# A graph stack of four layers: the gates' order of turns and buffers, and the start and evictions of the attention sums

## The edit

In the gates, `aT` has three buffers in place of two, `centre` follows a turn sooner, the first matmul of the candidate moves from `gates` into `candidate`, and TensorE's and ScalarE's parts stand in another order. In the gather half, row transposes stand ahead of the products on TensorE and `keep_values` comes a turn sooner. The first batch is united at the end of the gather half. In the sum half the exponential's table is loaded first, and a batch's sums are made, evicted and scattered from the last tile to the first in pieces of one, two and four tiles.

```diff
+PIECES = ((6, TB), (4, 6), (0, 4))
...
-        hT, z, z_part = ph.sb("hT", [P, R, GW]), ph.sb("z", [P, H, GW]), ph.sb("z_part", [P, H, GW])
-        aT, r, t = (ph.sb(n, [P, 2, GW]) for n in ("aT", "r", "t"))
+        aT, hT, z, z_part = ph.sb("aT", [P, H, GW]), ph.sb("hT", [P, R, GW]), ph.sb("z", [P, H, GW]), ph.sb("z_part", [P, H, GW])
+        r, t = (ph.sb(n, [P, 2, GW]) for n in ("r", "t"))
...
-                        (centre, 7), ring=R)
+                        (centre, 6), ring=R)
...
+            def candidate(g, s, k, back):
                 if back >= 2:
                     pe.wait_ge(cand_ready, g - 1)
-                pe.matmul(psC[:, s % 2, :], W["h"][:, 1, :], aT[:, s % 2, :], start=True, stop=False).then_inc(gated, 1)
-
-            def candidate(g, s, k, back):
+                pe.matmul(psC[:, s % 2, :], W["h"][:, 1, :], aT[:, s % H, :], start=True, stop=False)
                 pe.wait_ge(reset, g + 1)
...
-            over_groups(pe, NG, (spread.turn(pe), 1), (gates, 2), (candidate, 3), (place_sums, 1), (turn_back, 5), ring=R)
+            over_groups(pe, NG, (spread.turn(pe), 1), (gates, 2), (turn_back, 5), (place_sums, 1), (candidate, 3), ring=R)
...
-                if back >= 2:
-                    act.wait_ge(gated, g - 1)
-                nc.scalar.activation(aT[:, s % 2, :], psA[:, :], ACT.Copy).then_inc(aT_ready, 1)
+                if back >= H:
+                    act.wait_ge(cand, g - H + 1)
+                nc.scalar.activation(aT[:, s % H, :], psA[:, :], ACT.Copy).then_inc(aT_ready, 1)
...
-            over_groups(act, NG, (squash_z, 3), (bend, 4), (store, 6), (spread.keep_rows(nc, act), 1), (squash_r, 2), (sums_out, 1),
-                        (above_mean, 7), ring=R)
+            over_groups(act, NG, (squash_z, 3), (bend, 4), (store, 6), (spread.keep_rows(nc, act), 1), (above_mean, 7),
+                        (squash_r, 2), (sums_out, 1), ring=R)
...
                 over_groups(dve, EG, mark, choose, note, (note_spread, 1))
+                dve.wait_ge(keys_in, 32)
+                unites = Chain(dve, united, UNITE_STEPS, passed)
+                unites.start(0)
+                unite(nc, sh, unites, first_eq, first_row, key[:, 0:TB], keyf[:, 0], count, way[:, 0], junk)
                 dve.wait_ge(rooted, 1)
...
-                over_groups(pe, EG, look, (multiply, 2), turn_marks, (turn, 1))
+                over_groups(pe, EG, look, (turn, 1), (multiply, 2), turn_marks)
...
-                over_groups(act, EG, (keep_values, 3), *find.scalar_parts(nc, act), (transposed, 1))
+                over_groups(act, EG, (transposed, 1), (keep_values, 2), *find.scalar_parts(nc, act))
...
-                    batch_sums(pe, lambda j: psS[:, s % 2, j * D:(j + 1) * D], eq[:, s % 2], msg[:, s]).then_inc(summed, 1)
+                    for n, (low, high) in enumerate(PIECES):
+                        for a in range(high - 1, low - 1, -1):
+                            for b in range(a, TB):
+                                at = block_at(b, b) + a * P
+                                i = pe.matmul(psS[:, s % 2, n, (a - low) * D:(a - low + 1) * D], eq[s % 2][:, at:at + P],
+                                              msg[:, s, b, :], start=b == a, stop=b == TB - 1)
+                        i.then_inc(summed, 1)
...
+                nc.scalar.activation(warm[:, :], sh.eps[:, :], ACT.Exp).then_inc(warmed, 1)
...
-                    nc.scalar.activation(sums[:, s, :], psS[:, s % 2, 0:TB * D], ACT.Copy).then_inc(sums_ready, 1)
+                    for n, (low, high) in enumerate(PIECES):
+                        act.wait_ge(summed, len(PIECES) * g + n + 1)
+                        nc.scalar.activation(sums[:, s, low * D:high * D], psS[:, s % 2, n, 0:(high - low) * D], ACT.Copy
+                                             ).then_inc(sums_ready, 1)
...
-                    pool.wait_ge(sums_ready, g + 1)
-                    wait_apart(pool, msg_ready, 2 * (g + 1), passed)
+                    pool.wait_ge(msg_ready, 2 * (g + 1))
                     if back:
                         wait_apart(pool, landed, g * 16 * TB, passed)
-                    for j in range(TB):
+                    for j in range(TB - 1, -1, -1):
+                        for n, (low, high) in enumerate(PIECES):
+                            if j == high - 1:
+                                wait_apart(pool, sums_ready, len(PIECES) * g + n + 1, passed)
```

More of the change, by code:

```diff
@@ L244, in unite @@
     chain.done(nc.vector.scalar_tensor_tensor(way, count[:, :], 0.0, way, ALU.is_gt, ALU.mult))
[L247 to L254, removed]
 class Lookup:
@@ L2011, in gated_nodes @@
         z_in, r_in, z_ready, r_ready = (ph.sem(n) for n in ("z_in", "r_in", "z_ready", "r_ready"))
-        reset, gated, cand, cand_ready = (ph.sem(n) for n in ("reset", "gated", "candidate", "candidate_ready"))
+        reset, cand, cand_ready = (ph.sem(n) for n in ("reset", "candidate", "candidate_ready"))
         mixing, back_turned, added = ph.sem("mixing"), ph.sem("back_turned"), ph.sem("added")
@@ L2165, in gates @@
                 pe.matmul(psR[:, :], W["r"][:, 0, :], hT[:, s, :], start=True, stop=False)
-                pe.matmul(psR[:, :], W["r"][:, 1, :], aT[:, s % 2, :], start=False, stop=True).then_inc(r_in, 1)
+                pe.matmul(psR[:, :], W["r"][:, 1, :], aT[:, s % H, :], start=False, stop=True).then_inc(r_in, 1)
                 if back:
                     pe.wait_ge(z_summed, g)
-                pe.matmul(psZ[:, :], W["z"][:, 1, :], aT[:, s % 2, :], start=True, stop=True).then_inc(z_in, 1)
+                pe.matmul(psZ[:, :], W["z"][:, 1, :], aT[:, s % H, :], start=True, stop=True).then_inc(z_in, 1)
+            def candidate(g, s, k, back):
                 if back >= 2:
                     pe.wait_ge(cand_ready, g - 1)
-                pe.matmul(psC[:, s % 2, :], W["h"][:, 1, :], aT[:, s % 2, :], start=True, stop=False).then_inc(gated, 1)
-            def candidate(g, s, k, back):
+                pe.matmul(psC[:, s % 2, :], W["h"][:, 1, :], aT[:, s % H, :], start=True, stop=False)
                 pe.wait_ge(reset, g + 1)
@@ L2240, in attend @@
         weight, spread = keep.sb("weight", [P, EG * T]), keep.sb("spread", [P, EG * T])
+        NB = ET // TB
+        flat = src_rows.rearrange("g (o w) -> o (g w)", o=1)
+        key, first_row = keep.sb("keys", [P, ET], I32), keep.sb("first_key_row", [P, BW], I32)
+        first_eq, junk = keep.sb("first_eq", [P, block_at(TB, TB)]), keep.sb("junk", [P, block_at(TB, TB)])
+        keyf, count, way = keep.sb("keyf", [P, R, TB]), keep.sb("count", [P, TB]), keep.sb("way", [P, R, TB])
+        keys_in, united = keep.sem("keys_in"), keep.sem("unite_steps")
         with ExitStack() as inner:
@@ L2265, in _ @@
                 find.load(sp)
+                sp.dma_start(key[:, :], sources).then_inc(keys_in, 16)
+                sp.dma_start(first_row[:, :], flat[:, 0:BW].to_broadcast([P, BW])).then_inc(keys_in, 16)
                 def load(g, s, k, back):
@@ L2356, in attend @@
             ph = Phase(sh, tag + "sum_", inner)
-            NB = ET // TB
             tiles = values[:, :, :].rearrange("p g (j d) -> p (g j) d", j=T)
-            key, row = ph.sb("keys", [P, ET], I32), ph.sb("key_row", [P, R, BW], I32)
+            row = ph.sb("key_row", [P, R, BW], I32)
             msg, sums = ph.sb("msg", [P, R, TB, D]), ph.sb("sums", [P, R, TB * D])
-            eq, junk = ph.sb("eq", [P, 2, block_at(TB, TB)]), ph.sb("junk", [P, block_at(TB, TB)])
-            keyf, count, way = ph.sb("keyf", [P, R, TB]), ph.sb("count", [P, TB]), ph.sb("way", [P, R, TB])
+            eq = [first_eq, ph.sb("second_eq", [P, block_at(TB, TB)])]
             to = ph.sb("to", [P, R, TB], I32)
-            psS = ph.ps("psS", [P, 2, 2 * GW])
-            keys_in, loaded = ph.sem("keys_in"), [ph.sem(f"key_row_in{s}") for s in range(R)]
-            united, msg_ready, summed = ph.sem("unite_steps"), ph.sem("msg_ready"), ph.sem("summed")
+            psS = ph.ps("psS", [P, 2, len(PIECES), GW])
+            loaded = [ph.sem(f"key_row_in{s}") for s in range(R)]
+            msg_ready, summed = ph.sem("msg_ready"), ph.sem("summed")
             sums_ready, landed = ph.sem("sums_ready"), ph.sem("scatters_landed")
@@ L2370, in attend @@
                 "top", "all_top", "minus_top", "total", "all_total", "inverse"))
+            warm, warmed = ph.sb("warm", [P, 1]), ph.sem("exp_warmed")
             pad_in, steps, weight_set = ph.sem("outside_in"), ph.sem("steps"), ph.sem("weight_set")
@@ L2376, in _ @@
                 sp.dma_start(pad[:, :], outside).then_inc(pad_in, 16)
-                sp.dma_start(key[:, :], sources).then_inc(keys_in, 16)
-                flat = src_rows.rearrange("g (o w) -> o (g w)", o=1)
                 def load(g, s, k, back):
@@ L2393, in _ @@
                 nc.vector.reduce_max(top[:, :], logit[:, :], AX_X).then_inc(steps, 1)
-                dve.wait_ge(keys_in, 16)
                 def weights(g, s, k, back):
```

(19 more changed lines are left out.)

## The program it belongs to

```python
# third layer: agg is the sum of edge messages at each node
hx = jnp.concatenate([node_feats, agg], axis=-1)
z = jax.nn.sigmoid(hx @ W_z + b_z)
r = jax.nn.sigmoid(hx @ W_r + b_r)
h_tilde = jnp.tanh(jnp.concatenate([r * node_feats, agg], axis=-1) @ W_h + b_h)
return (1.0 - z) * node_feats + z * h_tilde
...
# fourth layer, on h = relu(layernorm(x))
h = x @ W
h_src = h[src]
h_dst = h[dst]
edge_e = h_src @ a[:d_out] + h_dst @ a[d_out:]
attention = jax.nn.softmax(edge_e, axis=0)
msgs = attention[:, None] * h_dst
out = jax.ops.segment_sum(msgs, src, num_segments=n_nodes)
```

## Baseline

| what | value |
|---|---|
| median of three runs | 4420.47 us (4417.97 to 4423.18) |
| the profiled execution, its span | 4419.1 us, 4416.9 us |
| busy over the span: PE, DVE, ACT, POOL | 78%, 70%, 46%, 60% |
| gates, steady state: start of one z addition (L2067) to the next | 3399.42 to 3407.26 us |
| gather half: last gather ends, square root on ACT ends | 3909.3 us, 3921.3 us |
| sum half: table load of ACT ahead of the exponential | 1.28 us |
| sum half: 196 indirect DMAs (L2463) | 329.3 us busy, 146.8 us idle before them |
| of that idle: landing of the batch before, issue, the first message | 68.7, 62.0, 16.0 us |

### Profiler output for the unedited kernel

The page is one execution under the profiler, slowest core; times in us unless marked ns, Lnnn a source line. Parts: engine busy times, 40 slices in busy tenths (PEclk is TensorE's granted clock), DMA queues, the critical chain, the costliest instruction groups (busy, mean ns, idle before and its releaser), DMA issues. The chain is left out here.

```text
span 4416.9 us, 85622 instructions
## 1 busy us (share of the span) xinstructions
PE 3447.0 (78%) x18076; PEld 2395.4 (54%) x18076; DVE 3110.5 (70%) x11417; ACT 2028.6 (46%) x4453; POOL 2648.3 (60%) x3536
## 2 busy tenths in 40 slices
PE   4666476999899899777896999888888877965552
PEld 2332233888677799633684555554444445655542
DVE  8776676888554577667676888668888886676552
ACT  5776233888544333233334888755555552320000
POOL 0565575222376466677456777566666666747766
PEclk9898798999999999899997999999999998987776
DMA  0342112455599799611695666455555552224433
GB/s 16 98 89 63 46 51 65 156 162 164 183 327 323 258 316 317 226 51 51 234 336 171 207 212 211 172 179 183 184 183 183 183 179 56 53 65 59 55 51 28
DMA packets 453631, 679.02 MB, mean 154 GB/s; under 512 B 117182, under 2 KB 198376, under 8 KB 453430
## 3 DMA queue, kind: packets, MB, share of 16 engines
q1 hardware_dynamic: 324952, 484.08, 34.1%
q0 software_dynamic: 72128, 91.02, 9.9%
q10 hardware_dynamic: 56448, 102.79, 6.3%
HBM read 430.98 MB, written 246.63 MB: 153 GB/s over the span
## 5 line engine op out<-in xcount | busy, mean ns | idle before, releaser
L1136 POOL COPY nodes_cut<-sums_by_node 128x128 f32 x1568 | 478.0, 347 | 498.8 <-PE nodes_psK L1147 397.4
L1040 PE MATMUL edges_psS<-edges_own,edges_x 128*128 128x512 f32 (+3 forms) x1176 | 389.4, 480 | 199.5 <-issue 126.4
L1040 PEld LDWEIGHTS edges_psS<-edges_own,edges_x 128*128 128x128 f32 x1176 | 231.9, 207 | 415.4 <-issue 351.2
L1846 POOL DMA_INDIRECT edges_x<-x,edges_ends x392 | 375.1, 957 | 135.0 <-issue 111.3
L2463 POOL DMA_INDIRECT out<-attend_sum_sums,attend_sum_to x196 | 329.3, 1680 | 146.8 <-DMA out<-attend_sum_sums,attend_sum_to 68.7
L253 PE MATMUL attend_sum_psS<-attend_sum_msg,attend_sum_eq 128*128 128x128 f32 x1568 | 233.7, 323 | 206.5 <-DVE attend_sum_msg L2418 206.5
L253 PEld LDWEIGHTS attend_sum_psS<-attend_sum_msg,attend_sum_eq 128*128 128x128 f32 x1568 | 228.4, 237 | 211.8 <-DVE attend_sum_msg L2418 165.4
L707 POOL DMA_INDIRECT sorted_records<-spread_records,spread_to x196 | 192.4, 982 | 240.6 <-DVE spread_to L640 183.9
L1161 PE MATMUL nodes_psP<-nodes_sum_rows,nodes_place 128*128 128x128 f32 x2352 | 332.1, 284 | 0.0
L1156 ACT ACTIVATE nodes_sum_rows<-nodes_psK 128x512 f32<-128x512 f32 x392 | 232.9, 594 | 188.0 <-PE nodes_psK L1147 178.9
L1161 PEld LDWEIGHTS nodes_psP<-nodes_sum_rows,nodes_place 128*128 128x128 f32 x2352 | 286.6, 192 | 31.1 <-issue 21.1
(11 more groups left out here) (299 smaller groups left out, 9624.9 us busy)
## 6 DMA issues: line engine op xcount, KB each, us to landing
nodes_rank_row<-rank_rows SPq DMA_DIRECT2D x392, 128.0 KB
rows_turned<-edges_node_hT SPq DMA_DIRECT2D x98, 512.0 KB
nodes_hT<-rows_turned SPq DMA_DIRECT2D x196, 256.0 KB, 4.5
x<-nodes_new ACTq DMA_DIRECT2D x196, 256.0 KB, 4.7
above_rows<-nodes_above_mean SPq DMA_DIRECT2D x98, 260.0 KB, 4.3
h<-nodes_h ACTq DMA_DIRECT2D x98, 256.0 KB, 3.0
edges_node_x<-h SPq DMA_DIRECT2D x98, 256.0 KB, 4.5
near_rows<-edges_node_near SPq DMA_DIRECT2D x98, 256.0 KB
```

Of the source, the lines that this page charges most:

```text
L1040: i = pe.matmul(psS[:, s % 2, 0:w], x[:, s, j, :], own[:, s % 2, j, 0:w], start=j == T - 1, stop=j == 0)
L1136: i = nc.gpsimd.tensor_copy(self.cut[:, s % 2, j * P:(j + 1) * P], self.so.sums[:, bass.ds(at, P)])
L1846: pool.indirect_dma_start(x[:, s, j, :], None, table, at).then_inc(gathered[s], 16)
```

## Measured

Run time went down by 1.3%.

| | before | after |
|---|---|---|
| median | 4421.83 us (4417.97 to 4424.49, 4 runs) | 4364.91 us (4361.28 to 4369.64, 4 runs) |
| ratio, 95% interval | 1 | 0.9873 (0.9855 to 0.989) |
| profiled execution, its span | 4419.1 us, 4416.9 us | 4369.6 us, 4367.6 us |
| gates: first to last aggregation of the means | 2904.3 to 3647.3: 743.0 us | 2903.0 to 3582.8: 679.8 us |
| gather half: first gather to the square root | 3662.0 to 3920.8: 258.8 us | 3597.4 to 3879.1: 281.7 us |

The kernel is 57 us faster, 1.3%. The two profiled executions are 49.3 us apart in span: the gates give 63.2 us, the start of the sums 10.5 us, the gather half takes 22.9 us back, the scatters 2.2 us; what is left over, 0.7 us of gain, lies between and around these stages.

A forecast was written before the change was run, and what follows sets the result against it. The prediction took a store loop to bound the gates, GpSimd the gather half (TensorE after the change), and scatters the later batches. It summed 4420 - 15 + 12 - 13 + 4 = 4408 us, range 4374 to 4432.

The forecast's parts named there:

- What bounds the gates: Gates: a 7.84 us turn is a loop through the above_mean store, with 0.79 us of VectorE idle before the aggregation.
- the wait for above_mean on VectorE: Gates: removing this 0.55 us a turn only lengthens VectorE's wait for the store.
- which should get some 0.15 us shorter: Gates: tanh comes over 1 us earlier, GpSimd's products no longer overlap the reset product; 15 us off over 98 turns.
- The gather half: Gather half: the stall for turned marks grows from 0.4 to about 0.8 us, making TensorE the limit; 12 us on.
- strongest way to a slower kernel: Gates win nothing and the gather half's stall grows 0.6 us in each of 49 groups, 29 us: 4440 us.
- The start of the sums: Sum half's start: early unite saves 3.7 us, the table 1.3, a one-block first piece about 8.3; 13 us off.
- early unite: Before the sum half: saves 3.7 us; its 7.9 us hides in VectorE's 9.5 us of idle before the square root.
- Later batches: Sum half: bound by scatters and their landing, so pieces win nothing; three more separate waits a batch cost about 4 us.

## Review

### Why the prediction was wrong

The measured time, 4364.9 us, lies 43 us below the 4408 us that were forecast and under the range. The direction was right, and so was the reading of what bounds the gates; one term was far too small, and one on the other side, the gather half, was half of what it should be.

**The main cause.** In each of the 98 turns of the gates VectorE multiplies r with h (two inputs in SBUF) shortly before it adds z, and this product is on a loop that closes through a store: SyncE issues the store of above_mean about 1 us after the z addition, VectorE's aggregation, which writes into the buffer that the store frees, waits until it has landed, and then come the reset product and the next z addition. Before, a GpSimd product was under way when the reset product started in 96 of the 98 turns, with 0.75 us of it still to go (median), and the reset product ended 0.55 us behind it. GpSimd's products wait for ScalarE's tanh, and tanh stood behind the writing of above_mean, which waited 1.8 us a turn for VectorE to centre the mean. The change centres a turn sooner: that wait is gone, tanh starts 1.3 us after the start of a z addition in place of 2.6 us, and a GpSimd product is under way at the start of the reset product in 7 turns of 98. The reset product's durations before and after, from the trace's rows for its tile:

```profile
L2078 DVE TENSOR_TENSOR nodes_r<-nodes_r,nodes_hT x98: 660/1298/1612, 2880.6 to 3629.7; 128x512 f32<-128x512 f32 x98
```

```profile
L2069 DVE TENSOR_TENSOR nodes_r<-nodes_r,nodes_hT x98: 655/682/1249, 2883.9 to 3565.7; 128x512 f32<-128x512 f32 x98
```

(Columns: count, shortest, median and longest in ns, first and last start.) And the same instructions as a group, with their busy us and mean ns:

```profile
L2078 DVE TENSOR_TENSOR nodes_r<-nodes_r,nodes_hT 128x512 f32<-128x512 f32 x98 | 124.8, 1274 | 11.1 <-ACT nodes_r L2201 11.1
```

```profile
L2069 DVE TENSOR_TENSOR nodes_r<-nodes_r,nodes_hT 128x512 f32<-128x512 f32 x98 | 70.8, 722 | 16.8 <-ACT nodes_r L2192 16.7
```

The product took 54 us less in all, of the 63 us that the gates got shorter. The rest is about the size of what the store gained: from its issue to the aggregation the median was 4.57 us before and 4.44 us after. Why it landed sooner was not tried.

**What bounds the gates: right.** I took the 0.79 us of idle before the aggregation for the landing of the store. With six above_mean buffers in place of three and nothing else changed, the kernel before took 4350.7 us, 69 us less, and the idle was gone (part of that gain was a shorter reset product, 0.87 us in place of 1.30); with the same six buffers in the kernel after (and the gather half's old order) the gates took 96 us less again. With the change the idle even grew, from 0.84 to 1.97 us in the median: the wait for above_mean on VectorE that the change removes (0.55 us a turn) bought nothing, as forecast, for VectorE only stood longer before the store. That this wait too comes to 54 us over 98 turns is chance.

**The step that failed: "which should get some 0.15 us shorter. Over 98 turns: 15 us off."** The way there was right: GpSimd's products no longer ran beside VectorE's reset product. The size was not: the product's mean fell by 0.55 us, 54 us over the 98 turns. Nothing is given from which the 0.15 us was worked out, while the trace before had the product at 0.66 us at its shortest, against a median of 1.30.

What decides is which GpSimd instruction has begun, and how much of it is left: VectorE's product ends 0.55 us behind it. A GpSimd product of 1.27 us had 0.75 us left in the median. After the change it is GpSimd's copies of the next group's sums that stand beside the reset product. VectorE waits for them too, but one takes 0.29 us and had 0.13 us left, so VectorE's product takes 0.68 us in the median, and it is the next copy that waits and takes 0.75 us. So in these traces it is the length of the GpSimd instruction that counts, and not whether it has one input or two: with four more copies put beside the reset product, it took 0.70 us in the median, and in one turn that was followed four copies took 1.47 us beside it and 1.00 us without it. In the kernel with only TensorE's half of the change, one execution shows both sides: 1.31 us where GpSimd's product came first, 0.66 us where VectorE's came first by 0.01 us, and then 1.77 us for GpSimd's.

The Trainium skill, page "SBUF — State Buffer", section "SBUF: two separate sides", says that VectorE and GpSimd share one port pair as an exclusive lock: of a VectorE instruction with two SBUF inputs and a GpSimd instruction that reads SBUF, the one that starts first keeps the pair for the whole instruction, and the other fully blocks. The traces agree on the blocking, with 0.55 us from the end of GpSimd's product to the end of VectorE's, and with GpSimd's product at 1.60 and 1.77 us where it came second. Where the recorded starts lie very close, they do not tell who wins: in one turn of the same execution GpSimd's product is recorded 0.05 us ahead, and it is still the one that waits (1.84 us, and 0.66 us for VectorE's).

**Which part of the change did it.** With centre a turn sooner and above_mean earlier on ScalarE, alone, the kernel took 4355.5 us; with TensorE's order, the moved matmul and three aT buffers, alone, 4416.5 us, ratio 0.9991 (0.9981 to 1.0001). So the gain of the gates comes from the first of these, and removing TensorE's wait for tanh, 1.4 us a turn, bought nothing by itself.

**The gather half: right in kind, half of the size.** Forecast: the stall for the turned marks grows from 0.4 to 0.8 us a group and makes TensorE the limit, 12 us. Measured (medians): the stall grew from 0.41 to 1.01 us, a group from 5.07 to 5.68 us, and the stage by 22.9 us. Growth by 0.6 us a group was what the prediction had named as its strongest way to a slower kernel; that half of it came true, but not its other half, gates that win nothing. The turned marks now stand last on TensorE, and ScalarE's copy of them starts 0.3 us after they are there, behind keep_values. With the old orders put back (and six buffers in the gates) the half was 26 us shorter, and TensorE's idle time for the marks was 19 us again, as before, in place of 47 us. TensorE's order and ScalarE's were put back together, so how the 26 us divide between them is not shown.

**The start of the sums: 10.5 us for 13.** The early unite, the loaded table and the small first piece paid as forecast: the reciprocal followed the total 3.6 us sooner, the exponential no longer waited 1.3 us for its table, and the first scatter came 4.3 us after the reciprocal in place of 12.3. Two things were missing. GpSimd's first reduction started 5.7 us after the maximum in place of 3.4 us; in the other traces it was 3.2 to 3.7 us with the old form of the sums and 5.1 to 6.3 us with the new one. The profile calls this idle time "issue"; what fills it was not tried. And the early unite was to hide in VectorE's idle time before the square root, but ended 0.6 us after it.

**Later batches: right in kind, half of the size.** Forecast: 4 us more. First to last scatter went from 458.5 to 460.7 us (457.1 to 457.5 us in the other traces with the old form, 460.0 to 462.9 us in those with the new one). What the pieces win and what the extra separate waits cost was not measured apart. Put together, in the two traced executions: -63 + 23 - 10.5 + 2 = -48.5 us (their spans are 49.3 us apart, the medians 57 us), where the prediction had -15 + 12 - 13 + 4 = -12.

### What to carry to other kernels

When a loop closes through a store, look for its members: here a store of some 4.5 us from its issue to the instruction that waits for it, an aggregation, a product and an addition. Shortening any of them pays once for every turn, and work that leaves VectorE but is not on the loop pays nothing; three more buffers take the store out of the loop, which gave 69 us from the kernel before, where the reordering alone gave 65 us, and 96 us more on top of the reordering. Where a VectorE instruction with two inputs runs beside GpSimd instructions, compare each duration with that of the same shape elsewhere in the trace: 1.3 us against 0.66 us for one shape is a wait in disguise, and here GpSimd's work a microsecond earlier removed it. Short GpSimd instructions beside it cost VectorE far less than long ones. What runs last in TensorE's turn has nothing behind it that hides its eviction, so it is worth trying a long part after a transpose whose copy the next turn needs first.

### What the runs showed of the hardware that was not expected

- The profile books VectorE's wait for GpSimd as duration, not as idle time: the reset product is listed with 1.31 us and no idle in front. The same wait can hit tiny instructions: in the kernel with one more GpSimd product, a VectorE copy of 4 elements per partition is listed with 1.30 us. It is recorded 0.01 us ahead of a GpSimd product of 1.27 us and ended 0.02 us after it, so it lost where the reset product, 0.01 us ahead as well, won:

```profile
3361.50 1.30 DVE L2104 COPY nodes_variance<-nodes_above_mean 128x4 f32 x1
3361.51 1.27 POOL L2130 TENSOR_TENSOR nodes_t<-nodes_t,nodes_hT 128x512 f32<-128x512 f32 x1
```

- A kernel can have two rhythms on the same inputs. With TensorE's half alone one execution went from turns near 7.85 us to a stretch of 13 turns near 7.1 us and back. With one more GpSimd product the executions fell into two heaps 60 us apart, 1.4%, at granted clocks of 0.92 in both; that these heaps are two such rhythms is likely but not shown, as only the lower one was traced.

- The same store of 260 KB took different times as the work around it moved. From its issue to its landing the profile has medians of 4.3, 4.2 and 3.8 us, and to the waiting aggregation it was 4.57, 4.44 and 4.02 us, in the kernel before, the kernel after and the kernel with one more GpSimd product. Being on the loop, this counts in every turn, and its cause is open.
